# Three attentions as lists of units that run over the four batches

## The diff under test

Attentions 1 and 2 run as one list of 40 units over the four batches, attention 3 as one of 64; the scores of a batch's first three units are issued ahead of the values of the last three units of the batch before. The next batch's maxima come two to a unit in units 0 to 5 (attentions 1 and 2) or one to a unit in heads 0 to 11 (attention 3), the shift at unit 6 or head 12. In attention 3 chunk c of the projection is transposed at head 9 + c and multiplied at head 10 + c, the last two chunks at heads 0 and 1 of the next batch; from the second batch on the maxima have one bank instead of two, and the transposes use one bank instead of two. The transposed output of attentions 1 and 2 moves from bank 0 to bank 7. The norms of later batches move to other units, one of them ahead of the first unit, and a few matmuls on constants (pe_keep_clock) are added at the start of attentions 1 and 2. The arithmetic of the outputs stays.

```diff
-        NORM_ORDER = [(2, 0), (2, 1), (2, 2), (3, 0), (2, 3), (3, 1), (3, 2), (3, 3)]
+        NORM_ORDER = [(2, 0), (2, 1), (2, 2), (2, 3), (3, 0), (3, 1), (3, 2), (3, 3)]
...
-        MAX_DENSE = {0: (0,), 1: (1,), 2: (2, 3), 3: (4, 5), 4: (6, 7), 5: (8, 9), 6: (10, 11)}
-        MAX_LATE = {4: (0, 1), 5: (2, 3, 4), 6: (5, 6, 7), 7: (8, 9), 8: (10, 11)}
...
+        def norm_ahead(l):
+            return norm_of(2, 1) if l == 1 else norm_of(4, B - 1)
         def dense_steps(l, b, t):
-            return () if b == B - 1 else (MAX_LATE if l == 1 else MAX_DENSE).get(t, ())
+            return (2 * t, 2 * t + 1) if b < B - 1 and t < 6 else ()
+        def max_banks(l, b):
+            return 1 if l == 3 and b else 2
...
+        def pe_attn3(pe):
...
+            def turn(k):
+                b, c = divmod(k, 8)
+                pe.wait_ge(s["on"], 16 * b + 2 * c + 2)
+                if k >= 1:
+                    pe.wait_ge(Z["at"], s["cb"] + k)
+                for q in range(QT):
+                    last = nc.tensor.transpose(bank(1, 128, off=128 * q), attn[:, q, 128 * c:128 * c + 128], identf[:])
+                last.then_inc(Z["atp"], 1)
+            def project(k):
...
+                pe_out_chunk(pe, s, b, c, 8, "wo3")
+            pe_shift(pe, s, 0)
+            for u in range(3):
+                scores(u)
+            for u in range(U3):
+                b, h = divmod(u, 16)
+                if h == 13:
+                    values(u)
+                if u + 3 < U3:
+                    scores(u + 3)
+                if h != 13:
+                    values(u)
+                if h >= 10:
+                    project(b * 8 + h - 10)
+                if h < 2 and b:
+                    project(b * 8 - 2 + h)
+                if h >= 9:
+                    turn(b * 8 + h - 9)
+                if h == 0 and b:
+                    turn(b * 8 - 1)
+                if b < B - 1 and h < 12:
+                    pe_max(pe, 3, b + 1, h)
...
+                if h == 12 and b < B - 1:
+                    pe_shift(pe, s, b + 1)
+            project(B * 8 - 2)
+            turn(B * 8 - 1)
+            project(B * 8 - 1)
...
         def pe_dense(pe, l):
...
+            for j in range(12):
+                pe_max(pe, l, 0, j)
+                if l == 2:
+                    pe_keep_clock(pe, 1, spare=3)
+                if l == 1 and j == 9:
+                    pe_norm(pe, norm_ahead(l))
...
+            pe_keep_clock(pe, 4, spare=3)
             shift(0)
-            for t in range(3):
-                scores(0, t)
-            for b in range(B):
+            pe_keep_clock(pe, 2, spare=3)
+            for n in range(3):
+                scores(n)
+            if l == 2:
+                pe_norm(pe, norm_ahead(l))
+            for n in range(U):
+                b, t = divmod(n, NT)
                 m = norm_slots(l, b)
-                if b:
+                if t == 7:
+                    values(n)
+                if n + 3 < U:
+                    scores(n + 3)
+                if t != 7:
+                    values(n)
+                if t == 0 and b:
                     turn(b - 1)
...
+                if t == 1 and b:
+                    project(b - 1)
+                for j in dense_steps(l, b, t):
+                    pe_max(pe, l, b + 1, j)
+                if t - 3 in m:
...
+                    pe_norm(pe, m[t - 3])
+                if t == 6 and b < B - 1:
+                    shift(b + 1)
...
+        def act_attn3(act):
...
+            for u in range(B * 16):
+                b, h = divmod(u, 16)
+                act.wait_ge(s["sT"], u + 1)
+                act_exp(act, s, 0, u, KC, src=bank(2 + u % 3, S, KC))
+                if h >= 11:
+                    copy_out(b * 8 + h - 11)
+                if h < 3 and b:
+                    copy_out(b * 8 + h - 3)
...
+        def dve_attn3(dve):
+            s = L[3]
+            for u in range(B * 16):
...
+                if b < B - 1 and h == 12:
+                    dve_shift(dve, s, b + 1, 16, 12)
...
                 dve_head(dve, s, b, h, 16, 1)
+                if b < B - 1 and h < 12:
+                    dve_max(dve, 3, b + 1, h)
+                if h == 2 and b:
+                    dve.wait_ge(Z["op"], s["cb"] + 8 * b)
+                    dve_res(dve, 3, s, b - 1)
+                    dve_stats(dve, nx)
...
+                if h == 4 and b:
+                    dve_scale(dve, nx)
```

More of the change, by code:

```diff
@@ L727, in pe_max @@
                 pe.wait_ge(N["xh"], turn_of(2 * l, b) + 1)
-            if j >= 2:
-                pe.wait_ge(s["mx"], b * 12 + j - 1)
+            nb = max_banks(l, b)
+            if j >= nb:
+                pe.wait_ge(s["mx"], b * 12 + j + 1 - nb)
             xq = xh[:, b, 128 * q:128 * q + 128]
-            o = bank(j % 2, n * KC)
+            o = bank(j % nb, n * KC)
             last = nc.tensor.matmul(o, xq, Mh[:, b, h0:h0 + n, :].rearrange("p h k -> p (h k)"), start=True, stop=l != 1)
@@ L751, in ahead, with norm3, scores @@
             return m["b"] < B - 1
[L753 to L763, removed]
+        def norm3(b):
+            return norms(6, b)[0]
+        def pe_attn3(pe):
+            s = L[3]
+            U3 = B * 16
+            def scores(u):
+                b, h = divmod(u, 16)
+                if h == 0:
+                    pe.wait_ge(Z["nmT"], s["zb"] + b + 1)
+                    pe.wait_ge(N["xl"], turn_of(6, b) + 1)
+                if u >= 3:
+                    pe.wait_ge(s["ex"], u - 2)
+                o = bank(2 + u % 3, S, KC)
                 mh, ml = Mh[:, b, h, :], Ml[:, b, h, :]
@@ L768, in scores, with values @@
                 nc.tensor.matmul(o, sel0[:, h:h + 1].to_broadcast([128, KC]), nmT[:], start=False, stop=True).then_inc(s["sT"], 1)
[L770 to L773, removed]
+            def values(u):
+                b, h = divmod(u, 16)
+                pe.wait_ge(s["pl"], u + 1)
+                if u >= 2:
+                    pe.wait_ge(s["on"], u - 1)
+                vh, vl_ = vslice(3, b, h)
                 for q in range(QT):
[L775 to L778, removed]
+                    o = bank(5 + u % 2, 65, off=65 * q)
+                    ph, pl = Ph[u % 3][0:KC, 128 * q:128 * q + 128], Pl[u % 3][0:KC, 128 * q:128 * q + 128]
                     nc.tensor.matmul(o, ph, vh, start=True, stop=False)
@@ L782, in values @@
                 last.then_inc(s["pv"], 1)
[L784 to L795, removed]
-                    pe_router(pe, 3, 0)
@@ new lines, in project @@
+            def project(k):
+                b, c = divmod(k, 8)
+                if c == 0:
+                    pe.wait_ge(N["xt"], turned[0])
+                    if b == B - 1:
+                        pe.wait_ge(F[3]["c"], 1)
+                pe_out_chunk(pe, s, b, c, 8, "wo3")
[3 more added lines that the diff above has]
+            for u in range(U3):
+                b, h = divmod(u, 16)
+                if h == 13:
[14 more added lines that the diff above has]
+                    pe_max(pe, 3, b + 1, h)
+                if h == 3 and b == B - 1:
+                    pe.wait_ge(done, B * 6 + b)
+                    pe_router(pe, 3, 0)
+                if h == 6:
+                    if b == B - 1:
+                        pe.wait_ge(F[3]["c"], 1)
+                    pe_norm(pe, norm3(b))
+                if h == 12 and b < B - 1:
+                    pe_shift(pe, s, b + 1)
@@ L803, in pe_dense, with scores @@
+            project(B * 8 - 2)
+            turn(B * 8 - 1)
+            project(B * 8 - 1)
         def pe_dense(pe, l):
             s = L[l]
[L806 to L810, removed]
+            U = B * NT
             def shift(b):
                 pe_shift(pe, s, b)
-            def scores(b, t):
-                n = b * NT + t
+            def scores(n):
+                b, t = divmod(n, NT)
@@ L840, in values @@
                 for q in range(QT):
+                    if t == 0 and b and q % 2 == 0:
+                        pe.wait_ge(s["on"], 2 * (b - 1) + q // 2 + 1)
                     o = bank(5 + q // 2, 9 * (h1 - h0), off=144 * (q % 2) + 9 * h0)
@@ L849, in turn @@
                 pe.wait_ge(s["on"], 2 * b + 2)
+                pe.wait_ge(N["xt"], turned[0])
+                if b:
+                    pe.wait_ge(done, B * 2 * l + b)
                 for q in range(QT):
-                    last = nc.tensor.transpose(bank(0, 128, off=128 * q), attn[:, q, 0:128], identf[:])
+                    last = nc.tensor.transpose(bank(7, 128, off=128 * q), attn[:, q, 0:128], identf[:])
                 last.then_inc(Z["atp"], 1)
             def project(b):
-                pe.wait_ge(N["xt"], turned[0])
@@ L856, in project @@
                 pe_out_chunk(pe, s, b, 0, 1, f"wo{l}")
-            shift(0)
-            for t in range(3):
-                scores(0, t)
-            for b in range(B):
-                m = norm_slots(l, b)
-                if b:
-                    turn(b - 1)
```

(151 more changed lines are left out.)

21 lines of the change are left out of this document (7 added, 14 removed).

## The computation

```python
x = x + L0_xattn(ctx, layernorm(x), ...)
x = x + L0_ffn(layernorm(x), ...)
x = x + L1_xattn(layernorm(x), ctx, ctx, mask, Wq, bq, Wk, bk, Wv, bv, Wo, bo)   # 16 heads of 8
x = x + L1_ffn(layernorm(x), ...)
x = x + L2_xattn(layernorm(x), ctx, Wq, Wk, Wv, Wo)                              # 16 heads of 8
x = x + L2_ffn(layernorm(x), ...)
x = x + L3_xattn(layernorm(x), ctx, gamma, beta, Wq, Wkv, Wout, bout, gate)      # 16 heads of 64, x layernormed twice
x = x + L3_ffn(layernorm(x), ...)

# the core of each attention, b batch, h head, 512 queries, 77 keys
scores = einsum('bqhd,bkhd->bhqk', q * scale, k)
out = einsum('bhqk,bkhd->bqhd', softmax(scores), v).reshape(b, 512, heads * width) @ Wout
```

## Where the time went without the edit

| | us |
|---|---|
| median of 3 runs | 1358.07 |
| lowest, highest | 1355.01, 1358.21 |
| the profiled execution's own time | 1356.85 |
| its span in the profile | 1355.1 |

### Profiler output for the unedited kernel

The page is one execution under the profiler, slowest core; times in us unless marked ns, Lnnn a source line. Parts: engine busy times, 40 slices in busy tenths (PEclk is TensorE's granted clock), DMA queues, the critical chain, the costliest instruction groups (busy, mean ns, idle before and its releaser), DMA issues.

```text
span 1355.1 us, 26290 instructions
## 1 busy us (share of the span) xinstructions
PE 1112.7 (82%) x10126; PEld 694.9 (51%) x10126; DVE 865.5 (64%) x2193; ACT 743.6 (55%) x1501; POOL 687.3 (51%) x688
## 2 busy tenths in 40 slices
PE   4578989989996998987899867768888878888766
PEld 2235555655654554544556534445555446656666
DVE  3667667777446974554678744558878855564498
ACT  2256656756773624344566345446776645455355
POOL 2145665655784514445477645524455545364266
PEclk9599999999997999998999988879998979899888
DMA  4000000001002100000000000010000000000000
GB/s 158 1 1 22 27 16 17 17 16 33 17 17 37 41 1 1 1 1 1 14 1 2 2 1 0 2 31 1 1 1 1 1 1 1 1 1 1 2 9 25
DMA packets 9351, 17.79 MB, mean 13 GB/s; under 512 B 5004, under 2 KB 5730, under 8 KB 8892
## 3 DMA queue, kind: packets, MB, share of 16 engines
q1 hardware_dynamic: 9228, 16.12, 4.1%
HBM read 14.52 MB, written 1.05 MB: 11 GB/s over the span
## 4 chain that ended last, share of the span: by engine, by line
PE 55%; DVE 23%; POOL 10%; ACT 6%; issue 5%; SPq 1%; DMA 0%; POOLq 0%; DVEq 0%; ACTq 0%
POOL P L1024 4%; DVE xn L267 4%; PE ps L988 3%; DVE mx L746 3%; PE ps L309 3%; PE ps L2066 3%; PE ps L2055 2%; DVE mx L1182 2%; PE ps L2056 2%; PE ps L2057 2%; POOL rstd L283 2%; PE ps L1173 2%; PE ps L1244 2%; PE ps L1247 2%; PE ps L1246 2%
## 5 line engine op out<-in xcount | busy, mean ns | idle before, releaser
L1024 POOL TENSOR_TENSOR P<-P 128x512 bf16<-128x512 f32 (+1 forms) x304 | 353.3, 1177 | 309.3 <-ACT P L1009 308.0
L1006 ACT ACTIVATE P<-ps 128x512 bf16<-128x512 f32 (+1 forms) x272 | 161.9, 595 | 96.4 <-PE ps L1247 31.7
L1009 ACT ACTIVATE P<-ps 128x512 f32<-128x512 f32 (+1 forms) x272 | 161.8, 595 | 32.6 <-POOL P L1024 32.6
L1182 DVE TENSOR_REDUCE mx<-ps 128x1 f32<-128x589 f32 x128 | 96.9, 767 | 77.5 <-PE ps L1176 75.8
L746 DVE TENSOR_REDUCE mx<-ps 128x6 f32<-128x462 f32 x144 | 80.1, 581 | 74.2 <-PE ps L732 40.4
L267 DVE TENSOR_SCALAR xn<-x,mv,rstd 128x128 f32<-128x128 f32 x128 | 75.0, 647 | 32.2 <-POOL rstd L283 32.2
L2265 POOL TENSOR_SCALAR work<-work 128x512 f32<-128x512 f32 x36 | 35.0, 971 | 97.1 <-DVE work L2223 97.1
L1932 POOL TENSOR_TENSOR work<-work 128x512 bf16<-128x512 f32 x48 | 55.7, 1161 | 44.5 <-ACT work L1905 44.3
L2303 PE MATMUL ps<-fh,xh 128*128 128x128 bf16 x256 | 50.2, 235 | 15.8 <-DVE x L2432 12.8
L1173 PE MATMUL ps<-work,xh 128*128 128x512 bf16 x128 | 52.0, 410 | 12.2 <-DVE mx L1182 11.2
L2146 ACT ACTIVATE work<-ps,cols 128x512 f32<-128x512 f32 x72 | 47.3, 688 | 22.8 <-PE ps L2057 22.5
(11 more groups left out here) (445 smaller groups left out, 3926.1 us busy)
## 6 DMA issues: line engine op xcount, KB each, us to landing
work<-in_fw SPq DMA_DIRECT2D x12, 503.0 KB, 3.4
pw<-in_pw SPq DMA_DIRECT2D x1, 2240.0 KB, 9.4
attn<-in_selB SPq DMA_DIRECT2D x4, 308.0 KB, 3.9
x<-in_x SPq DMA_DIRECT2D x1, 1024.0 KB, 4.9
attn<-in_g SPq DMA_DIRECT2D x1, 1024.0 KB
out_x<-x SPq DMA_DIRECT2D x4, 256.0 KB, 2.0
attn<-in_g SPq DMA_DIRECT2D x1, 512.0 KB
V<-in_selA SPq DMA_DIRECT2D x1, 308.0 KB, 3.0
```

Of the source, the lines that this page charges most:

```text
L1006: nc.scalar.activation(Ph[n % 3][0:rows, :], src, ACT.Exp, **kw)
L1009: nc.scalar.activation(Pf[n % 2][0:rows, :], src, ACT.Exp, **kw).then_inc(s["ex"], 1)
L1024: nc.gpsimd.tensor_tensor(Pl[n % 3][0:rows, :], Pf[n % 2][0:rows, :], Ph[n % 3][0:rows, :], ALU.subtract).then_inc(s["pl"], 1)
L1182: nc.vector.tensor_reduce(mx[:, q, h:h + 1], ps[:, p:p + 512 + KC], AX, ALU.max).then_inc(L[0]["mx"], 1)
```

## A guess before measuring

TensorE, in its program order, was taken to set the pace in the three later attentions. Savings of 28 + 19 + 8 = 55 us, less 5 us for new in-order waits, gave 1308 us, range 1286 to 1334.

## Timing with the edit

The edit saved 3.7% of the run time.

| | before | changed |
|---|---|---|
| median of 4 runs, us | 1358.01 | 1307.69 |
| lowest, highest, us | 1355.01, 1358.21 | 1305.32, 1309.13 |
| ratio to before | | 0.9633, 95% interval [0.9613, 0.9653] |
| span of the profiled execution, us | 1355.1 | 1305.4 |
| granted clock, mean | 0.919 | 0.940 |

The changed kernel is 50.3 us faster (1358.01 - 1307.69). The same stretches as in the earlier trace rows, from one shift copy or residual to the next, read so in the kernel after; the columns are those of the earlier trace rows. First a middle batch of attention 1, then one of attention 2, then two middle batches and the last batch of attention 3.

The account below looks back on a forecast made before the run.

Parts of the forecast that it names:

- What bounds the stages: Three later attentions: TensorE, in program order, sets the pace; in attention 2 maxima, shift and norm line up at each batch's end.
- Attention 3, forecast 28 us: Last attention: seven of eight projection chunks move among the heads, floor 37.8 of 43.9 us; 7 us a batch, 28 us saved.
- Attention 1, forecast 8 us: Attention 1: a middle batch goes from 34.2 us, 29.6 busy, to 31.5 us; about 8 us saved over three borders.
- attention 2, forecast 19 us: Attention 2: with scores crossing the batch's end, a middle batch goes from 27.4 to 22.5 us; 19 us over four batches.
- Warm-ups and the early norm: Warm-up matmuls and the early norm: their effects were said to roughly cancel, with no us given.
- Five us taken off for new in-order waits: Each projection chunk's transpose, copy and projection now stand between heads; 5 us of new waits taken off the 55 us gain.
- the strongest way in which the forecast saw the change turn slower: 32 chunks each make TensorE wait about 1.8 us for ScalarE's copy: 58 us lost, 1362 us; chance of slower 0.04.

## Looking back

### Why the prediction was right, and where its terms were not

The prediction was 1308 us with a range of 1286 to 1334; measured were 1307.69 us. It was right in sign, size and in what bounds the stages, but the total agrees better than its terms do.

**The cause.** The kernel became 50.3 us faster because the list orders fill TensorE's idle time at the ends of the batches, and TensorE then also runs at a higher clock: in the three attentions its idle time fell by 30.6 us and its busy time by 21.0 us. Two undoings show it. With the scores held back at each border of attentions 1 and 2, and nothing else undone, the kernel lost 23.5 us (11.1 us in attention 1 and 10.6 in attention 2 by the profiles), and the granted clock of attention 2 fell from 0.92 to 0.86. With the output projection of attention 3 put back in a block, it lost 18.5 us, 15.0 of them in attention 3, the whole gain of that stage; in that run 6.7 us of TensorE's waiting is for the shift, a wait that the changed kernel doesn't show, so the block alone may cost less. By the ratios these two make 42 us of the 50, if they add, which was not tried together. The warm-up matmuls are worth some 4 to 7 us. Attention 2 is 13.0 us shorter than before even without the crossing; 3.0 of that are the warm-ups, and the other 10 are, by elimination, the new order of maxima, shift and norms, which was not isolated. The ratios leave less for it, 1 to 4 us, and each of their differences has a margin of some 4 us, so its size is open.

**What bounds the stages: right.** The step was that TensorE, in program order, sets the pace, and waits at the batch ends. In attention 2 its wait for GpSimd's low part of P led with 23.3 us and is 2.9 us now. Less right was the name: the forecast had maxima, shift and norm stand in line at the batch's end, and TensorE's own waits for the maxima and the shift were only 2.0, 1.7 and 1.0 us there; the norm did stand in line in GpSimd's list, where its low part (1.11 us) lay between two parts of P at that border. With the scores held back but the new order kept the wait for GpSimd was 12.0 us, so order and crossing took about half of its fall each.

**Attention 3, forecast 28 us, measured 13.9: mis-sized by half.** The step took TensorE's idle time in the stage, 30.3 us before, to vanish nearly whole, 7 us a batch. It fell by 10.7 us, to 19.6. A middle batch went from 43.9 to 40.2 and 40.5 us, and its idle time from 6.1 to 3.65 and 4.0 us. The end of the last batch did better: VectorE's wait before the last residual fell from 13.6 to 5.3 us. What remains in a middle batch stands at its start, where VectorE does the residual and the norm of the batch before beside its heads and maxima. Busy time by stretch of the changed kernel, the start and the rest of a middle batch (TensorE, weight loads, VectorE, ScalarE, GpSimd, then TensorE's granted clock):

```profile
1111.00:1121.60 10.60, 7.31 (x68) 4.33 (x67) 10.32 (x29) 4.29 (x8) 5.66 (x6) 0.84 0.01 2
1121.60:1152.00 30.40, 30.05 (x321) 23.61 (x321) 13.40 (x39) 19.15 (x37) 14.88 (x13) 1.00 0.01 2
```

In the first 10.6 us VectorE is busy for 10.32 us and TensorE for 7.31; in the other 30.4 us TensorE is busy for 30.05 us at full clock. The forecast compared TensorE with the others over the whole batch, where VectorE has room (22.96 of 43.9 us before, 22.95 of 40.2 now), and did not look at what stands close together. No single wait that was tried holds that idle time: with a second bank for the maxima TensorE's 6.7 us of waiting for VectorE's maxima went, its wait for GpSimd rose from 5.4 to 10.6 us and idle time stayed at 19.3 us; with the norm spread over more heads, so that VectorE's extra work stands less close, idle time fell by 2.0 us. Neither made a difference of the whole kernel that clears its interval.

**Attention 1, forecast 8 us, measured 14.1 (12.4 by the 116.6 us that the same code took in other runs); attention 2, forecast 19 us, measured 23.6: both too small.** The step let the idle time of a batch shrink, but left the busy time as it was. For a middle batch of attention 2 it had 22.5 us with TensorE's 19.5 us of work, so 3.0 us idle; measured are 20.6 us, 16.9 busy and 3.7 idle. For attention 1 it had 31.5 us with 29.6 busy, so 1.9 idle; measured are 29.5 us, 27.75 busy and 1.75 idle. The idle time was right, and the clock was the term left out. Of the 37.7 us of the two stages, 17.7 are less busy time for the same work, at a granted clock of 0.97 and 0.92 where it was 0.92 and 0.81. At a border of attention 2 in the kernel before, the first scores of a batch ran at half clock, behind waits of 3.3 and 1.3 us for GpSimd:

```profile
862.00:869.00 7.00, 5.74 (x30) 2.37 (x28) 1.47 (x4) 2.76 (x5) 2.98 (x4) 0.52 0.01 4
```

A granted clock of 0.52 means nearly all of those 7 us of the kernel before at the lower level, 1.2 GHz. From the start of one 512-column matmul to the next that kernel's trace has 0.43 us there and 0.22 us at the full clock. The Trainium skill, TensorE: Matmul & The Clock Gate, section "Wait — 56ns, not 53.3ns?", gives 426.7 and 215.7 ns from start to start for the same width; the trace agrees.

**Is it then the clock?** Not by itself. Warm-up matmuls put into the idle time of the kernel before, with all else as it was, shortened attentions 1 and 2 by 5.6 us each, 11.2 of the 37.7 us that these stages gained in the changed kernel, and left the whole kernel where it was (1354.20 us, ratio 0.9992, interval 0.9979 to 1.0005).

**Warm-ups and the early norm "roughly cancel", no term given: open.** Taken out of the changed kernel, the warm-ups cost 4.1 us in and ahead of attention 2 by the profiles, 6.5 us by the ratios. The early norm's price was not measured by itself, so whether the two cancel is not shown.

**Five us taken off for new in-order waits: right in kind.** The waits were there, most of them inside attention 3's term: 6.7 us for VectorE's maxima, which stand behind the residual and norm of the batch before in its list and have one bank, where none showed before. In front of the norm's transposes TensorE now waits 2.5 us in attention 1, where no such wait was listed, and 4.8 us in attention 2, where it was 0.6. The 32 chunks' waits on ScalarE's copy, the strongest way in which the forecast saw the change turn slower, came to 2.3 us in all of attention 3, not 58. (Its time, 1358 - 55 + 58, is 1361 us and not the 1362 that the forecast gives.) The errors of the terms, 14 us too much in attention 3 and 10.7 too little in the other two, cancelled with the 5 us taken off to within 2 us: the total was hit by luck as well as by reading.

### What to carry to other kernels

Where engines run their own lists in order, a batch's last units and the next batch's first ones belong in one list: issue the next scores ahead of the last values, and put work that only one engine does (here a projection of 13 us) among units where that engine idles. Price such a change by idle time of the bounding engine, and then look a stretch of a few units at a time at the other engines: one with room on average (here VectorE, 57% busy over a batch) can be busy without a break where its extra work stands close together, and TensorE idles there. Easing one such wait need not pay: here the next one took over. Check each term against its stage afterwards; a total that agrees can hide terms that are off by half.

### What the runs showed of the hardware that was not expected

What warm-up matmuls win in one stage need not show in the whole. Put alone into the idle time of the kernel before, they raised the granted clock from 0.92 to 0.96 and from 0.81 to 0.89 in attentions 1 and 2 and made these 11.2 us shorter, but the rest of the span, with the same code, took 9.2 us more: attention 3, for one, 4.0 us more at a clock of 0.89 instead of 0.91. These are single profiles, in which a stage with the same code scatters by some 2 us; the whole kernel's time, 1354.20 against 1355.52 us, says the same. Why the rest got longer is not shown.
